# An attention loop: joined operations, one division for key and value, fp32 projections

## The diff under test

The projections become plain fp32 matmuls of unsplit weights and unsplit columns; the fp32 projections of the time mixing (L1720 in the profile) are left alone. The normed rows move from VectorE to ScalarE, and the low parts of the columns go. GpSimd does nothing in the block loop. The three sums of squares, the three square roots, and pairs of products and of low parts become one operation each. Key and value are no longer scaled apart: the key's spectrum is multiplied by the reciprocal of the product of both magnitudes, with the value left as it is, so there are two divisions instead of three. TensorE's block loop is unrolled, and those of ScalarE and VectorE take two blocks in one turn. The buffers of the high and low columns are opened after the attention instead of before it. Of the diff, the new operations and their order are shown; the lines that they replace stand in the listing above.

```diff
+                dve.wait_ge(s_ready, 1)
+                dve.scalar_tensor_tensor(out=offset[:, :], in0=chip.mv[:, :, 0], scalar=-1.0, in1=rstd[:, :], op0=ALU.mult, op1=ALU.mult).then_inc(s_prep, 1)
...
-                    dve.tensor_copy(wf_hi[:, mt, w], src[:, 0:D]).then_inc(s_prep, 1)
-                    dve.tensor_copy(w_nyq[:, mt, w:w + 1], src[:, D:D + 1]).then_inc(s_prep, 1)
-                    dve.wait_ge(s_prep, 2 + 2 * n + 1)
-                    dve.tensor_tensor(wf_lo[:, mt, w], src[:, 0:D], wf_hi[:, mt, w].bitcast(F32), ALU.subtract).then_inc(s_we, 1)
+                    dve.tensor_copy(w_nyq[:, mt, w:w + 1], p_j[n % 4][:, D:D + 1]).then_inc(s_prep, 1)
+                    dve.tensor_copy(w_f[:, mt, w], p_j[n % 4][:, 0:D]).then_inc(s_we, 1)
...
+                        if 6 * i + n >= 4:
                             pe.wait_ge(s_fk, 6 * i + n - 3)
-                        elif not first:
-                            pe.wait_ge(s_fk, 6 * i + min(n - 1, 0))
-                        split_matmuls(pe, p_j[n % 4][:, :],
-                                      [(wf_hi[:, k, w, ri * P:(ri + 1) * P], wf_lo[:, k, w, ri * P:(ri + 1) * P]) for k in range(KT)],
-                                      [(chip.x_block(chip.x_hi, k, i), chip.x_block(chip.x_lo, k, i)) for k in range(KT)]).then_inc(s_pj, 1)
+                        for k in range(KT):
+                            mm = pe.matmul(p_j[(6 * i + n) % 4][:, :], w_f[:, k, w, ri * P:(ri + 1) * P], x_full[:, i % 2, k], start=(k == 0), stop=(k == KT - 1))
+                        mm.then_inc(s_pj, 1)
...
+                def rows(i, first=False):
+                    if not first:
+                        act.wait_ge(s_tr, KT * i)
+                    for t in range(BT):
+                        tile = ds(BT * i + t, 1)
+                        act.activation(xn[:, t:t + 1], chip.h[:, tile], ACT.Identity, bias=offset[:, tile], scale=rstd[:, tile]).then_inc(s_xn, 1)
+
+                def columns(i, kt):
...
+                    act.activation(x_full[:, ds(i % 2, 1), kt], p_t[:, :].unsqueeze(1), ACT.Copy).then_inc(s_xf, 1)
...
+                def spectra(i, parity):
+                    if not isinstance(i, int) or i > 0:
+                        act.wait_ge(s_pow, i)
+                    if not isinstance(i, int) or i > 1:
+                        act.wait_ge(s_oq, 2 * (i - 1))
...
                 def magnitudes(i):
+                    act.wait_ge(s_pow, i + 1)
+                    act.activation(mag[:], mag[:], ACT.Sqrt).then_inc(s_mag, 1)
+                    act.wait_ge(s_mag, i + 1)
+                    act.activation(mag[:, V], mag[:, V], ACT.Identity, bias=eps[:, :]).then_inc(s_me, 1)
+                    act.activation(div[:, 1], mag[:, Q], ACT.Identity, bias=eps[:, :]).then_inc(s_me, 1)
 
                 def reciprocals(i):
+                    act.wait_ge(s_d, i + 1)
+                    act.wait_ge(s_me, 2 * i + 2)
+                    act.activation(rec[:], div[:], ACT.Ln).then_inc(s_ln, 1)
+                    act.wait_ge(s_ln, i + 1)
+                    act.activation(rec[:], rec[:], ACT.Exp, scale=-1.0).then_inc(s_y0, 1)
+
+                def high(i, first=False):
+                    act.wait_ge(s_o, 2 * (i + 1))
+                    if not first:
+                        act.wait_ge(s_y, BT * i)
+                    act.activation(o_hi[:], o[:], ACT.Copy).then_inc(s_oh, 1)
+
+                def body(i, parity, ahead=2, first=False):
                     if ahead >= 1:
+                        spectra(i + 1, 1 - parity)
                     if ahead >= 2:
+                        rows(i + 2)
                     if ahead >= 1:
                         magnitudes(i + 1)
                     if ahead >= 2:
+                        columns(i + 2, 0)
                     if ahead >= 1:
                         reciprocals(i + 1)
+                    if ahead >= 2:
+                        columns(i + 2, 1)
+                    high(i, first)
...
+                def power(i):
+                    dve.wait_ge(s_sq, 6 * (i + 1))
+                    dve.tensor_tensor(mag[:], sq[:, :, 0], sq[:, :, 1], ALU.add).then_inc(s_pow, 1)
+
+                def divisors(i):
+                    dve.wait_ge(s_me, 2 * i + 1)
+                    dve.scalar_tensor_tensor(out=div[:, 0], in0=mag[:, K], scalar=EPS, in1=mag[:, V], op0=ALU.add, op1=ALU.mult).then_inc(s_d, 1)
+
+                def units(i, parity):
+                    dve.wait_ge(s_y0, i + 1)
+                    dve.wait_ge(s_fk, 6 * (i + 1))
+                    dve.tensor_tensor(div[:], div[:], rec[:], ALU.mult).then_inc(s_r, 1)
+                    dve.wait_ge(s_r, 2 * i + 1)
+                    dve.scalar_tensor_tensor(out=div[:], in0=div[:], scalar=2.0, in1=rec[:], op0=ALU.subtract, op1=ALU.mult).then_inc(s_r, 1)
+                    dve.wait_ge(s_r, 2 * i + 2)
+                    for w in range(2):
+                        f = kq[:, w, :, parity]
+                        dve.tensor_tensor(f, f, div[:, w:w + 1].to_broadcast([P, 2, BLK]), ALU.mult).then_inc(s_u, 1)
+
+                def products(i, parity):
+                    dve.wait_ge(s_u, 2 * i + 1)
+                    dve.tensor_tensor(m_re[:], kq[:, 0, 0, parity].unsqueeze(1).to_broadcast([P, 2, BLK]), value[:, :, parity], ALU.mult).then_inc(s_m, 1)
+                    for n, r in ((0, 1), (1, 0)):
+                        dve.tensor_tensor(m_im[:, n], kq[:, 0, 1, parity], value[:, r, parity], ALU.mult).then_inc(s_m, 1)
+
+                def sums(i):
+                    dve.wait_ge(s_m, 3 * (i + 1))
+                    for r, op in ((0, ALU.subtract), (1, ALU.add)):
+                        for b in range(BI):
+                            dve.tensor_tensor_scan(cum[:, r, b * S:(b + 1) * S], m_re[:, r, b * S:(b + 1) * S], m_im[:, r, b * S:(b + 1) * S],
+                                                   initial=0.0, op0=ALU.add, op1=op).then_inc(s_c, 1)
+
+                def unbind(i, parity):
+                    dve.wait_ge(s_c, 2 * BI * (i + 1))
+                    dve.wait_ge(s_u, 2 * (i + 1))
+                    for r, dst in ((0, m_re), (1, m_im)):
+                        dve.tensor_tensor(dst[:], cum[:], kq[:, 1, r, parity].unsqueeze(1).to_broadcast([P, 2, BLK]), ALU.mult).then_inc(s_oq, 1)
+                    dve.wait_ge(s_oq, 2 * (i + 1))
+                    if not isinstance(i, int) or i > 0:
+                        dve.wait_ge(s_ol, i)
+                    for r, op in ((0, ALU.add), (1, ALU.subtract)):
+                        dve.tensor_tensor(o[:, r], m_re[:, r], m_im[:, 1 - r], op).then_inc(s_o, 1)
+
+                def low(i):
+                    dve.wait_ge(s_oh, i + 1)
+                    dve.tensor_tensor(o_lo[:], o[:], o_hi[:].bitcast(F32), ALU.subtract).then_inc(s_ol, 1)
...
+                def residual(i):
                     dve.wait_ge(s_z, i + 1)
                     for t in range(BT):
                         h = chip.h[:, ds(BT * i + t, 1)]
                         dve.scalar_tensor_tensor(out=h, in0=alt_row[:, :].unsqueeze(1), scalar=nyq_z[:, t:t + 1], in1=h, op0=ALU.mult, op1=ALU.add).then_inc(s_hz, 1)
+
+                def results(i):
+                    dve.wait_ge(s_hz, BT * (i + 1))
+                    for t in range(0, BT, 2):
+                        h = chip.h[:, ds(BT * i + t, 2)]
+                        dve.wait_ge(s_y, BT * i + t + 2)
+                        dve.tensor_tensor(h, h, p_o[:, t:t + 2], ALU.add).then_inc(s_h, 1)
+                    dve.wait_ge(s_h, 2 * (i + 1))
+                    stats.block(dve, chip.h, chip.mv, i)
+
+                def body(i, parity, first=False, last=False):
+                    nyquist(i)
+                    units(i, parity)
+                    if not first:
+                        low(i - 1)
+                    products(i, parity)
+                    nyquist_unbind(i)
+                    if not last:
+                        power(i + 1)
+                    sums(i)
+                    residual(i)
+                    if not last:
+                        divisors(i + 1)
+                    unbind(i, parity)
```

More of the change, by code:

```diff
@@ L372, in attention_stage @@
         rstd = sb("rstd", [P, NT])
+        offset = sb("offset", [P, NT])
         eps = sb("eps", [P, 1])
@@ L387, in attention_stage @@
         s_ready = sem("rstd_ready")
+        s_zero = sem("zeros_ready")
+        s_zeroed = sem("slots_zeroed")
         s_xn = sem("xn_ready")
         s_tr = sem("transposed")
-        s_hi = sem("x_hi_ready")
         s_xf = sem("x_full_ready")
-        s_lo = sem("x_lo_ready")
         s_pj = sem("projected")
[L394 to L398, removed]
         s_sq = sem("squares_ready")
-        s_sum = sem("power_ready")
+        s_fk = sem("spectra_kept")
+        s_pow = sem("power_ready")
         s_mag = sem("magnitude_ready")
[L402 to L405, removed]
+        s_me = sem("magnitude_plus_eps")
+        s_d = sem("divisors_ready")
```

(198 more changed lines are left out.)

70 lines of the change are left out of this document (7 added, 63 removed).

## The program it belongs to

```python
def unit_projection(x):
    f = jnp.fft.fft(x)
    f = f / (jnp.abs(f) + EPS)
    return jnp.fft.ifft(f).real
...
query = unit_projection(jnp.einsum('bsd,ed->bse', x, Wq) + bq)
keys = unit_projection(jnp.einsum('bsd,ed->bse', x, Wk) + bk)
...
```

## Baseline

| what | value |
|---|---|
| median of 3 runs | 2261.88 us (2261.02 to 2266.56) |
| the profiled execution | 2262.76 us, span 2260.9 us |
| attention's blocks, from first `xn` (L703) to the gate's first instruction | 148.14 to 421.26 us |
| 300 to 400 us: busy VectorE, TensorE, ScalarE, GpSimd | 95.74, 63.56, 55.52, 42.93 us |
| 300 to 400 us: mean granted TensorE clock, as a share of full speed | 0.71 |
| whole span: busy VectorE, TensorE, ScalarE, GpSimd | 76%, 75%, 47%, 28% |

### Its profile

How to read it: one execution, slowest core, us unless ns; L and a number is a source line. 1 busy time by engine, 2 the same in 40 slices (tenths; PEclk the granted TensorE clock), 3 DMA queues, 4 the chain that set the end, 5 groups by cost and what they waited for, 6 DMA issues and landing times. The chain is left out here.

```text
span 2260.9 us, 29211 instructions
## 1 busy us (share of the span) xinstructions
PE 1705.2 (75%) x8484; PEld 1380.8 (61%) x8484; DVE 1728.1 (76%) x3152; ACT 1073.1 (47%) x1705; POOL 625.6 (28%) x455
## 2 busy tenths in 40 slices
PE   0046666435999699999999999927998489993876
PEld 0035555434888588888888888823454377883765
DVE  8948999654777578888888888846999477766787
ACT  0017665212333255555555555526887355542554
POOL 0204434104700213344433334320000133311553
PEclk9987776557999799999999999968999699996998
DMA  4320000111020334445544444340000100001001
GB/s 132 111 87 1 0 0 0 51 40 38 1 39 19 112 106 121 127 121 135 126 125 123 120 129 119 89 112 1 0 0 0 42 1 0 0 0 39 19 19 38
DMA packets 88122, 132.45 MB, mean 59 GB/s; under 512 B 26224, under 2 KB 67696, under 8 KB 86912
## 3 DMA queue, kind: packets, MB, share of 16 engines
q1 hardware_dynamic: 68352, 107.57, 15.4%
q0 software_dynamic: 19712, 24.20, 6.0%
HBM read 101.78 MB, written 30.04 MB: 58 GB/s over the span
## 5 line engine op out<-in xcount | busy, mean ns | idle before, releaser
L100 PE MATMUL p_r<-xs_hi,w_hi_r 128*128 128x512 f32 x736 | 295.5, 401 | 28.4 <-DVE g_r L1181 25.4
L102 PE MATMUL p_r<-xs_hi,w_lo_r 128*128 128x512 f32 x736 | 291.8, 396 | 0.0
L101 PE MATMUL p_r<-xs_lo,w_hi_r 128*128 128x512 f32 x736 | 291.3, 396 | 0.0
L1397 POOL DMA_INDIRECT h_acc<-y_out,slot_token x92 | 145.1, 1577 | 437.9 <-ACT y_out L1462 416.9
L100 PEld LDWEIGHTS p_r<-xs_hi,w_hi_r 128*128 128x128 f32 x736 | 139.4, 189 | 61.6 <-DVE g_r L1181 28.1
L1720 PE MATMUL p_j<-xa,wm_f 128*128 128x512 f32 (+1 forms) x384 | 169.8, 600 | 0.9 <-ACT gate L1804 0.9
L1389 POOL DMA_INDIRECT x_in<-token_rows,slot_token x92 | 113.2, 1230 | 180.3 <-POOLq L1204 150.1
L102 PEld LDWEIGHTS p_r<-xs_hi,w_lo_r 128*128 128x128 f32 x736 | 139.1, 189 | 32.4
L101 PEld LDWEIGHTS p_r<-xs_lo,w_hi_r 128*128 128x128 f32 x736 | 139.6, 190 | 28.7
L1157 ACT ACTIVATE lin_r<-p_r,b 128x512 f32<-128x512 f32 x184 | 124.5, 677 | 45.9 <-PE p_r L102 41.4
L1166 ACT ACTIVATE sg_r<-g_r 128x512 f32<-128x512 f32 x92 | 58.2, 633 | 182.9 <-DVE g_r L1183 182.9
(11 more groups left out here) (390 smaller groups left out, 5210.0 us busy)
## 6 DMA issues: line engine op xcount, KB each, us to landing
w_raw<-in_w SPq DMA_DIRECT2D x115, 512.0 KB, 3.6
h<-in_x SPq DMA_DIRECT2D x4, 1024.0 KB, 7.9
h_rows<-h SPq DMA_DIRECT2D x4, 1024.0 KB, 3.9
h<-h_rows SPq DMA_DIRECT2D x4, 1024.0 KB, 5.1
token_rows<-xn_rows SPq DMA_DIRECT2D x8, 512.0 KB, 3.0
h_acc<-h SPq DMA_DIRECT2D x8, 512.0 KB, 2.9
h<-h_acc SPq DMA_DIRECT2D x8, 512.0 KB, 8.7
out_h<-h SPq DMA_DIRECT2D x8, 512.0 KB, 2.9
```

What stands on the lines that cost most here:

```text
L100: pe.matmul(out, w_hi, m_hi, start=(first and k == 0), stop=False)
L101: pe.matmul(out, w_hi, m_lo, start=False, stop=False)
L102: mm = pe.matmul(out, w_lo, m_hi, start=False, stop=(last and k == n - 1))
L1397: pool.indirect_dma_start(scratch["h_acc"], bass.IndirectOffsetOnAxis(ap=route.token[:, BT * n + t, 0:1], axis=0), y_out[:, n % 2, t], Non ...
```

## A guess before measuring

VectorE's queue bounds the stage before, a cross-engine ring of about 26.5 us per block after. Seven steps save about 31 us, the start gives back 5, preparation returns 2: from 2262 to 2234 us, 8 in 10 between 2214 and 2253.

## On the chip

Faster: a run takes 1.1% less time than it did.

The changed kernel takes 2238.06 us (median of 4 runs, 2236.81 to 2239.43) against 2262.81 us before: a ratio of 0.9889, 95% interval 0.9871 to 0.9906, faster by 24.75 us. The forecast was 2234 us.

The account below looks back on a forecast made before the run.

Parts of the forecast that it names:

- VectorE is the bound before, with 30 us of work per block, and has 24 after: In the block stage, VectorE's queue sets the pace at about 31 us per block; its 30 us of work become about 24.
- the forecast's own terms: VectorE per block: loses 6 (divisions), 2.3 (residual), 2.8 (rows, low parts), 0.7 (scans); takes on 1.8, 1.2, 0.7, 1.4 us.
- Part of VectorE's time is stretch by GpSimd: Block stage: the same VectorE operation averages 1300 ns, but 0.69 us where GpSimd is still; the change empties GpSimd.
- A ring of 12.7 us plus 13.7 us of projections becomes the bound, 26.5 us per block: A closed chain across VectorE, ScalarE and TensorE, 12.7 us plus 13.7 of projections, makes a block about 26.5 us, above VectorE's 24.
- The projections run partly at half clock: TensorE's fp32 projections: 10.6 us per block at full clock, 13.7 with a few at half clock.
- TensorE might stay at half clock, and the kernel take 2290 us: Strongest opposing case: projections take 22 us, a block 35 us, the kernel about 2290 us; slower was given 0.06.
- Seven steps of 4.5 us save 31 us, the start gives back 5, the preparation returns 2: 28 us in all: Whole-kernel sum: seven block steps save about 31 us, work before the first block costs about 5, the weight preparation returns 2.
- the steady step: Time from one block to the next: about 31 us before, about 26.5 after; seven such steps save about 31 us.
- start and preparation: Serial fp32 projections and joined chain before the first block give back about 5 us; the weight split saved returns 2.

## Looking back

### Why the prediction was right

The main cause of the 24.75 us is that VectorE's list per block of 512 tokens fell from 29.5 to 22.6 us, while the time per block fell only from 31.3 to 27.4, because a ring became the bound: divisor on VectorE, Ln, Exp and the second column copy on ScalarE, the projections on TensorE, the squares, the power sum, the Sqrt and the divisor again. Moving one column copy ahead of Ln and Exp on ScalarE, which shortens that ring and takes nothing from VectorE, brought the block to 23.4 us and the kernel to 2214.67 us. Part of that is the clock: TensorE no longer stood still before the projections, and their first sixteen records took 7.13 us instead of 10.03.

- *VectorE is the bound before, with 30 us of work per block, and has 24 after.* Right: 29.5 of 31.3 us, and 22.6 of 27.4 (the forecast's own terms add up to 23.3). Of the 6.9 us, 1.5 come from GpSimd standing still (28.0 us busy when VectorE took over its nine operations and nothing else changed), 1.5 from dropping the third division (24.1 us busy with it put back), and 2.8 are the normed rows and the low parts of the columns, by what they took in the trace before (8.5 us in three blocks). The remaining 1.1 us, the joined operations among them, is not shown by a run of its own.
- *Part of VectorE's time is stretch by GpSimd* (its operations take longer while GpSimd works). Right, and shown twice. With six of GpSimd's nine operations per block cut to 8 columns in the kernel before, VectorE's busy time fell by 4.9 us per block and the kernel took 2232.34 us. With six operations that nobody waits for added to the 2214.67 us kernel, it took 2259.85 us, and VectorE was busy 28.7 us per block instead of 22.4. But GpSimd's operations had to be done by someone: moved to VectorE as they were, with nothing joined, they left 2255.59 us.
- *A ring of 12.7 us plus 13.7 us of projections becomes the bound, 26.5 us per block.* Right, a little short: 13.1 and 14.2 us, 27.3. That it is the ring and not VectorE's list is shown from both sides. Putting the third division back gave VectorE 1.5 us more per block and cost nothing (2235.68 us), while moving the row normalisation of a later block out of the ring, which leaves VectorE's list as it is, saved some 12 us more than the change alone (2228.04 us).
- *The projections run partly at half clock.* Right: granted 0.50 in their first 4.1 us, after TensorE had stood still for 4.6 us. With useless matmuls in that gap the clock there stayed at 1.00 and the kernel took 2221.30 us.
- *TensorE might stay at half clock, and the kernel take 2290 us.* It did not: the granted clock was 0.87 over the middle blocks, 0.75 before.
- *Seven steps of 4.5 us save 31 us, the start gives back 5, the preparation returns 2: 28 us in all.* The mechanism is right and the total 3 to 4 us too large; the mis-sized term is the steady step. From the traces: the first refinement of block 0 comes 3.0 us later (182.37 for 179.37 us). That start and preparation together cost the 3 us of the forecast is luck, since two errors cancel: the preparation returned 0.3 instead of 2, because TensorE's weight products pace it and not VectorE's copies (VectorE waits for each of the six, 4.5 us in all), and the start gave back 3.3 instead of 5. From there to the third block's Nyquist reciprocal the change saves 9.9 us. Of the five steps after that, the three in which both kernels run steadily save 3.9 each, not 4.5, because the ring is 27.3 and not 26.5; the last two save 2.9 together, since there the kernel before already had shorter blocks (29.3 and 27.5 us) with no later block to prepare. The last block and the tail save 2.4. That is 27 us of saving where 31 were forecast, and with the start 24.0 us of the stage instead of 28.

So the fp32 projections were not free: with three fp32r passes in their place, without the splitting, the kernel took 2218.31 us. What they bought, and what that run leaves out, is two VectorE subtractions of 512 columns and two ScalarE copies per block.

### What to carry to other kernels

When work is taken from the engine that sets the pace, follow the ring that then closes: list its members with their durations, and see which instruction stands in it only by its place in an in-order queue. Here one line moved on ScalarE was worth as much as the whole rewrite (2214.67 against 2238.06 and 2262.81 us). An engine that helps can cost the one it helps: subtract the stretch that shows in the helped engine's rows and price the helper's work there before counting the help as free.

### What the runs showed of the hardware

- A GpSimd tensor_tensor of 512 columns lengthened VectorE's concurrent two-input operations by some 1.06 us each time, whether they were adds, products or scans, and whatever their length (1.22 to 2.29, 1.74 to 2.75 us), though the tiles had nothing in common. The Trainium skill, "SBUF — State Buffer", section "Who interferes with whom", says that a VectorE instruction with two SBUF inputs contends with a GpSimd instruction that reads SBUF. The trace agrees.
- In that run the stretch goes with the number of GpSimd operations and not with the length of VectorE's: over six operations 6.34 us, about what the step grew by (23.4 to 29.5). In the last block of the kernel before, two GpSimd operations lengthened four residual updates by 2.0 us (3.66 against 1.65 us after the change). The price is not the same everywhere: cutting six operations to 8 columns freed 4.9 us of VectorE per block, 0.8 each.
- An fp32 matmul of 512 columns shows as two records; at full clock eight records, four matmuls, took 3.68 us, 0.92 us each, while twelve fp32r matmuls in their place took 3.03 us, 0.25 us each. The Trainium skill, "FP8 and Floating Point Precision", section "TensorE Precision Notes", says that true fp32 takes four passes through the array. The trace comes near that, with 3.6 times the time of an fp32r matmul.
- Joining operations alone returned little on VectorE: 1.22 us for a product of 1024 columns against 1.29 for two of 512.
